# The short path of two stacked cross-attention layers: layer one in float32 on array quarters, two banks per scan and exponential, maxima placed by TensorE

**Profiler page.** One profiled execution on the slowest core, in us unless ns is written; L12 is line 12 of the kernel. 1 busy time (PEld: TensorE's weight loads), 2 busy tenths in 40 slices (PEclk: granted clock), 3 DMA queues, 4 the chain that ended last, 5 costly groups with the idle time before them and its releaser, 6 DMA issues.

```text
span 319.1 us, 7907 instructions; the slowest of 8 cores (309.1 to 319.1 us)
## 1 busy us (share of the span) xinstructions
PE 270.6 (85%) x3056; PEld 158.3 (50%) x3056; DVE 219.6 (69%) x497; ACT 167.6 (53%) x345; POOL 25.7 (8%) x34
## 2 busy tenths in 40 slices
PE   5895896987979639798969999999999899999960
PEld 1563654766878525475633444554443323445640
DVE  5474985437844326889896799999999866776041
ACT  1121044355664204338346587777786666978950
POOL 8104910000021000000100000000000000000000
PEclk9597587599969955569995899999999677999995
DMA  6999132329229840020020000000000000000001
GB/s 141 267 176 182 28 111 80 119 90 234 56 52 154 105 52 0 0 36 2 4 47 4 2 2 1 4 0 4 3 4 0 3 0 2 2 2 2 3 2 43
DMA packets 12372, 16.14 MB, mean 51 GB/s; under 512 B 4663, under 2 KB 11080, under 8 KB 12232
## 3 DMA queue, kind: packets, MB, share of 16 engines
q10 hardware_dynamic: 5440, 8.60, 13.5%
q1 hardware_dynamic: 6888, 6.96, 10.3%
HBM read 10.25 MB, written 1.49 MB: 37 GB/s over the span
## 4 chain that ended last, share of the span: by engine, by line
PE 60%; DVE 13%; DMA 8%; issue 7%; ACT 5%; ACTq 3%; POOL 1%; SPq 0%; DVEq 0%; POOLq 0%
PE s_psum L2047 18%; PE s_psum L1992 11%; DVE s_m_parts L2290 9%; PE s_psum L2022 8%; DMA s_queries<-s_m_turned 6%; PE s_psum L2014 4%; ACT s_probs L2199 3%; PE s_psum L2085 3%; PE s_psum L2104 3%; PE s_psum L2114 3%; DMA s_hT<-in_ctxT 3%; PE s_psum L1964 2%; PE s_psum L2064 2%; PE s_psum L2057 2%; PE s_psum L1937 1%
## 5 line engine op out<-in xcount | busy, mean ns | idle before, releaser
L2290 DVE TENSOR_REDUCE s_m_parts<-s_psum 128x1 f32<-128x512 f32 (+4 forms) x282 | 157.1, 612 | 31.9 <-PE s_psum L1992 30.6
L2199 ACT ACTIVATE s_probs<-s_psum 128x512 f32<-128x512 f32 (+2 forms) x266 | 136.5, 584 | 69.7 <-PE s_psum L2014 34.8
L2047 PE MATMUL s_psum<-s_probs,s_values 128*32 128x128 f32 (+3 forms) x1736 | 85.1, 321 | 2.5 <-ACT s_probs L2199 2.5
L1992 PE MATMUL s_psum<-s_keys,s_queries 48*128 48x512 bf16 (+2 forms) x320 | 64.5, 377 | 10.1 <-ACT s_probs L2199 2.7
L2047 PEld LDWEIGHTS s_psum<-s_probs,s_values 128*32 128x32 f32 (+1 forms) x1736 | 45.2, 116 | 31.8 <-issue 21.1
L2022 PE MATMUL s_psum<-s_queries,s_keys 50*128 50x256 bf16 (+3 forms) x338 | 41.9, 311 | 5.8 <-DVE s_m_parts L2290 3.2
L1992 PEld LDWEIGHTS s_psum<-s_keys,s_queries 48*128 48x128 bf16 (+1 forms) x320 | 18.7, 102 | 32.2 <-ACT s_probs L2199 10.2
L2022 PEld LDWEIGHTS s_psum<-s_queries,s_keys 50*128 50x128 bf16 (+1 forms) x338 | 12.9, 95 | 29.9 <-DVE s_m_parts L2290 11.9
L2014 PE MATMUL s_psum<-s_queries,s_keys 99*128 99x128 bf16 (+1 forms) x192 | 19.2, 246 | 5.7 <-DMA s_queries<-s_m_turned 5.7
L2187 ACT CAST s_m_turned<-s_psum 8x128 bf16<-8x128 f32 (+1 forms) x21 | 5.3, 252 | 29.0 <-PE s_psum L2000 28.9
L2014 PEld LDWEIGHTS s_psum<-s_queries,s_keys 99*128 99x128 bf16 (+1 forms) x192 | 15.2, 115 | 10.4 <-DMA s_queries<-s_m_turned 6.5
(11 more groups left out here) (105 smaller groups left out, 205.9 us busy)
## 6 DMA issues: line engine op xcount, KB each, us to landing
s_keys<-s_kp ACTq DMA_DIRECT2D x2, 1203.0 KB, 17.5
s_mask<-in_mask ACTq DMA_DIRECT2D x2, 800.5 KB, 7.0
s_w_1q<-in_w_1q ACTq DMA_DIRECT2D x2, 640.0 KB, 4.9
s_hT<-in_ctxT SPq DMA_DIRECT2D x1, 1152.0 KB, 14.1
s_keys<-s_pc_k ACTq DMA_DIRECT2D x6, 176.2 KB, 7.5
s_keys<-s_pc_k SPq DMA_DIRECT2D x6, 176.2 KB, 8.6
s_w<-in_w ACTq DMA_DIRECT2D x2, 512.0 KB, 5.9
s_kp<-s_pc_k SPq DMA_DIRECT2D x2, 300.8 KB, 8.9
```

The costliest lines, as they stand in the source:

```text
L1992: last = mm(ps[:, i * w:(i + 1) * w], q, k, start=True, stop=True)
L2047: last = mm(out_ps[32 * j:32 * j + 32, 0:job.NQ], v, probs[0:r, (FIRST_UNIT[n] + unit) % NPROB, c:c + job.NQ], start=start, stop=stop)
L2199: nc.scalar.activation(probs[0:r, unit % NPROB, 0:c], bank(step)[0:r, 0:c], ACT.Exp, scale=SCALE[job.layer]).then_inc(probs_ready, 1)
L2290: dve.tensor_reduce(largest, bank(step)[:, 0:len(heads) * w].rearrange("p (j k) -> p j k", k=w), AX.X, ALU.max)\
```

**Timings so far.**

| | before |
|---|---|
| median of 3 runs | 320.95 us |
| span of the profiled execution, slowest core | 319.1 us |
| spans of the 8 cores | 309.1 to 319.1 us |
| mean granted TensorE clock, 8 cores | 0.836 to 0.869 |
| TensorE busy | 270.6 us (85%) |
| VectorE busy | 219.6 us (69%), 497 instructions |
| ScalarE busy | 167.6 us (53%), 345 instructions |
| GpSimd busy | 25.7 us (8%) |
| bytes moved by DMA | 16.14 MB |

**Reference program.**

```python
# layer one: 256 latents x attend to 1601 context rows (only where the mask is set, which the
# inputs do for a tail behind row 1200) and to themselves; 16 heads of 16
h = concatenate([ctx, x]); q = x @ q_w + q_b; k, v = split(h @ kv_w + kv_b)
attn = softmax(where(mask, q @ k.T / 16, -inf)); a = (attn @ v) @ out_w + out_b + x
x1 = gelu(rmsnorm(a) @ w1 + b1) @ w2 + b2 + x
# layer two: 32 query heads of 8 over 8 key heads, all 1601 context rows, mask is zero
q = x1 @ Wq + bq; k = ctx @ Wk + bk; v = ctx @ Wv + bv
a = softmax(q @ k.T / sqrt(8) + mask) @ v
y = layernorm(a @ Wo + bo + x1) * gamma + beta
```

**Modification.**

- Layer one no longer splits numbers into pieces. Queries, keys and values stay float32; the four heads of a job stand at partitions 0, 32, 64 and 96, each projected by its own 16-column matmul straight into that quarter, and its scores are float32 matmuls over 17 or 18 rows. No DMA spreads them. It covers 660 keys (before 705), as six blocks of 110.
- A scan reduces two banks (2x512 or 2x330 scores) with one instruction, and an exponential covers two banks (2x512 or 2x384).
- Minus the maximum is written by VectorE at the right column, and a TensorE product with the identity adds it to the queries in PSUM; ScalarE copies that back ("place"). No DMA. In layer two GpSimd splits it in two pieces.
- The queries of layer two are laid out by 192 selection matmuls ("sel") instead of 24 DMAs.
- All jobs have 128 queries. The denominators of two jobs (layer one) or four (layer two) are handled together, with one matmul a job that turns output and denominator, one reciprocal and one product; the layer's projection runs once per half of the queries.
- Biases are added by matmuls into PSUM. RMS and standard deviation are computed on GpSimd by a power, not by ScalarE's square root.
- Each engine has an order string of its own, and PSUM banks are given by a string.

```diff
+JOBS = [(0, G, h) for h in range(QB) for G in range(L0.NG)] + [(1, G, h) for h in range(QB) for G in range(L1.NG)]
+NJOBS, N0 = len(JOBS), QB * L0.NG
+
+SCANS = {0: [(p, c) for p in range(2) for c in range(2)], 1: [(jj, c) for jj in range(2) for c in range(3)] + [(None, 3)]}
+FILLS = {0: [(t, p) for t in range(2) for p in range(2)], 1: [(t,) for t in range(7)]}
+PRODS = {0: 2, 1: 7}
...
+PE_LANES = {
+    "A": [(kind, G) for G in range(4) for kind in ("q0", "k0")], "B": [("v0", b) for b in range(3)], "C": [("k1", c) for c in range(2)],
+    "D": [("v1", c) for c in range(4)], "E": JOB_LANES["scan"], "F": [("place", n) for n in range(NJOBS)], "G": JOB_LANES["fill"],
+    "H": JOB_LANES["prod"], "I": after_norms(("norm", "back"), "row", "final"),
+    "J": [x for h in range(QB) for x in [("turned", h), ("up", h, 0), ("up", h, 1), ("down", h), ("q1", h)] + [("sel", h, b) for b in range(4)]],
+    "K": [("flag",)]}
+DVE_LANES = {
+    "A": [("k0", 0), ("k0", 2)], "C": [("k1", c) for c in range(2)], "E": JOB_LANES["scan"], "F": [("max", n) for n in range(NJOBS)],
...
+PE_ORDER = (
+    "AABEEEAAAAAAEEBFEEGGGGEECCFEEGGGEGEBFEHHGGGGEEHHEEIHHFIEGGGGEHEEFHEEIEEGFIDIGEEJEEJJGGHGFJHEJEGGFHJJJJGEEDEEEDDHEEIGEIEEFGKGGGGGGHHEGHGHGEEE"
...
+                    if kind == "split":
+                        n = a[0]
+                        whole = minus_m1[:, n % M_RING].rearrange("p r j -> p j r")
+                        pool.wait_ge(maxed, n + 1)
+                        if n >= N0 + 2:
+                            pool.wait_ge(full["place"], n - 1)
+                        i = 2 * (n - N0)
+                        pool.tensor_copy(m_pieces[:, n % 2, :, 32::64], whole).then_inc(m_split, 1)
+                        pool.wait_ge(m_split, i + 1)
+                        pool.tensor_tensor(m_pieces[:, n % 2, :, 33::64], whole, m_pieces[:, n % 2, :, 32::64], ALU.subtract).then_inc(m_split, 1)
...
-                        sp.wait_ge(m_read, n + 1)
-                        if job.layer is L0:
-                            G, qb = job.streams[0]
-                            sp.dma_start(queries0[ONES_ROW + 1:ONES_ROW + 3, 4 * G:4 * G + 4, qb * P:(qb + 1) * P].rearrange("c j (b q) -> c j b q", q=P),
-                                         m_turned[0:8, n % 2]).then_inc(m_in[n % M_RING], 16)
-                        else:
-                            for r in range(2):
-                                row, k = 64 * r + Q1_ROWS, 2 * job.ROW_JQ
-                                sp.dma_start(queries1[row:row + 2, 2 * job.G:2 * job.G + 2, job.q].rearrange("c j (b q) -> c j b q", q=P),
-                                             m_turned[k * r:k * r + k, n % 2]).then_inc(m_in[n % M_RING], 16)
-                    if kind == "flag":
...
+                    if kind == "k0":
+                        G = a[0]
+                        if G == 0:
+                            pe.wait_ge(in_tail, 16)
+                            pe.wait_ge(tail_ready, 1)
+                        ps = take(step)
+                        for c in range(2):
+                            keys = slice(c * CH0, (c + 1) * CH0)
+                            mm(ps[:, c, 0:CH0], bias0[:, 1, G], rows2[:, keys], start=True, stop=False, skip_group_check=True)
+                        for i in range(HALVES):
+                            for c in range(2):
+                                for j in range(4):
+                                    w0, k0 = H + 64 * G + L0.D * j, S_FIRST + c * CH0
+                                    last = mm(ps[32 * j:32 * j + L0.D, c, 0:CH0], w_qk0[:, i, w0:w0 + L0.D], hT[:, i, k0:k0 + CH0],
+                                              start=False, stop=(i == HALVES - 1), skip_group_check=True)
+                        last.then_inc(full["k0"], 1)
...
-                                q, k = queries0[0:ONES_ROW + 1, 4 * G + j, qb * P:(qb + 1) * P], keys0[0:ONES_ROW + 1, 4 * G + j, k0:k0 + w]
-                            else:
-                                rows_of = slice(64 * r, 64 * r + Q1_ROWS)
-                                q, k = queries1[rows_of, 2 * G + j, qb * P:(qb + 1) * P], keys1[rows_of, G, k0:k0 + w]
-                            last = mm(ps[:, i * w:(i + 1) * w], q, k, start=True, stop=True)
-                        last.then_inc(ring_full, 1)
...
+                            p, c = SCANS[0][s]
+                            ps = take(step)
+                            for r in range(2):
+                                rows = slice(32 * (2 * p + r), 32 * (2 * p + r) + L0.D + 1)
+                                last = mm(ps[:, r, 0:CH0], queries0[rows, G, q], keys0[rows, G, c * CH0:(c + 1) * CH0], start=True, stop=True)
...
+                            jj, c = SCANS[1][s]
+                            ps = take(step)
+                            heads = (0, 1) if jj is None else (jj,)
+                            for i, head in enumerate(heads):
+                                w = TAIL_ROWS if jj is None else 512
+                                for r in range(2):
+                                    rows = slice(64 * r, 64 * r + 50)
+                                    last = mm(ps[:, r, i * w:(i + 1) * w], queries1[rows, 2 * G + head, q], keys1[rows, G, c * 512:c * 512 + w],
+                                              start=True, stop=True)
...
+                            mm(ps[:, 0:P], minus_m0[:, n % 2], ident[:], start=True, stop=False)
+                            mm(ps[:, 0:P], ident[:], queries0[:, G, q], start=False, stop=True).then_inc(full["place"], 1)
+                        else:
+                            pe.wait_ge(m_split, 2 * (n - N0) + 2)
                             pe.wait_ge(made, MADE["ident_b"])
-                        pe.wait_ge(m_step, 3 * (n + 1))
-                        k = 2 * JOBS[n].NJQ
-                        mm(take(step)[0:k, 0:P], m_pieces[:, 0:k], ident_b[:], start=True, stop=True).then_inc(ring_full, 1)
+                            ps = take(step)
...
-                                last = mm(ps[0:r, j * P:(j + 1) * P], keys0[0:ONES_ROW + 3, head, k0:k0 + r],
-                                          queries0[0:ONES_ROW + 3, head, qb * P:(qb + 1) * P], start=True, stop=True)
...
+                            part, p = FILLS[0][u]
+                            for i in range(3):
+                                for r in range(2):
+                                    rows, k0 = slice(32 * (2 * p + r), 32 * (2 * p + r) + L0.D + 2), (3 * part + i) * KB0
+                                    last = mm(ps[0:KB0, r, i * P:(i + 1) * P], keys0[rows, G, k0:k0 + KB0], queries0[rows, G, q], start=True, stop=True)
+                                    if i == 2:
...
+                                if JOBS[n][0] == 0:
+                                    k, d, v = KB0, L0.D + 1, values0[:, kb, 4 * G + j]
+                                    p = probs[0:k, slots[j // 2], j % 2, i * P:(i + 1) * P]
+                                else:
+                                    k, d = L1.ROWS[kb], L1.D + 1
+                                    v, c0 = values1[0:k, kb, G], (2 * i + j % 2) * P
+                                    p = probs[0:k, slots[0], j // 2, c0:c0 + P]
+                                last = mm(out_ps[32 * j:32 * j + d], v, p, start=(kb == 0), stop=(kb == (NB0, L1.NKB)[JOBS[n][0]] - 1))
...
-                        pe.wait_ge(widened, n + 1)
-                        ps = take(step)
-                        for qb in range(len(JOBS[n].streams)):
-                            last = mm(ps[:, qb * P:(qb + 1) * P], inverse_wide[:, n % 2, 4 * qb:4 * qb + 4].rearrange("p j r -> p (j r)"), ident[:],
-                                      start=True, stop=True)
-                        last.then_inc(ring_full, 1)
...
+                            c0 = (n - first) * k
+                            last = mm(ps[:, c0:c0 + k], out_T[:, n % T_RING], pick[layer][:].rearrange("p j d -> p (j d)"), start=True, stop=True)
+                        last.then_inc(full["norm"], 1)
+                    if kind == "back":
+                        m = a[0]
+                        pe.wait_ge(att_made, m + 1)
+                        cols = slice(m % 2 * P, m % 2 * P + P)
+                        mm(take(step)[:, 0:P], att[:, m // 2 % 2, cols], ident[:], start=True, stop=True).then_inc(full["back"], 1)
+                    if kind in ("row", "final"):
...
+                        for s in range(4):
+                            for k in range(3):
+                                for r in range(2):
+                                    last = mm(ps[64 * r:64 * r + 64, s * P:(s + 1) * P], select[:, k, 4 * b + s], pc_q1[:, r, k, h * P:(h + 1) * P],
+                                              start=(k == 0), stop=(k == 2), skip_group_check=True)
+                        last.then_inc(full["sel"], 1)
...
+                        nc.scalar.activation(probs[0:k, unit % NPROB, :, 0:cols], pair(step)[0:k, :, 0:cols], ACT.Exp,
```

(81 more changed lines are left out.)

1186 lines of the change are left out of this document (540 added, 646 removed).

**Predicted.** Layer two, with VectorE and TensorE both busy, was taken to set most of the time, while layer one waits; 321 - 15 (layer two) - 18 (transfers) - 10 (earlier start) + 6 (replacements) + 10 (TensorE) = 294 us, range 268 to 316.

**Effect.** Change in run time: +16.0%.

The changed kernel takes 373.77 us, the median of 4 runs (369.63 to 380.39), against 321.18 us for the kernel before, which has a fourth run by now: 1.160 times the time before, with a 95% interval of 1.148 to 1.171. I had predicted 294 us. In some executions the cores of one die run at a lower clock and take some per cent longer; the medians hold all executions, the ratios and intervals only those without it, and a time stands without a ratio where too few of those were taken.

The account below looks back on a forecast made before the run.

Parts of the forecast that it names:

- 12 shorter: Stretch before layer two's first fill: transfers' 18 us and about 10 us earlier start, against 6 us given back and TensorE's net 10.
- TensorE pays ... net 10 us: TensorE: float32 fills cost 26 us, other added products 25 us more than before; shared denominators and projections return 15 us.
- one sum of 25 us: TensorE: projections on quarters, bias products, placing and selection together cost 25 us more than before.
- 26 us by my sum: TensorE, layer one: 192 float32 fills, two side by side, cost 96 x 0.27 = 26 us.
- the transfers' 18 us: Layer one: DMAs placing the maxima, 6% of the chain, leave it and save 18 us.
- the earlier start's 10 us: Layer one: the first scan needs no spreading by DMA, so it comes about 10 us earlier.
- The way to the other side: TensorE: float32 matmuls on quarters don't run side by side, another 35 us, giving 329 us; slower by over 1%: 0.12.
- the 15 us for layer two: Layer two: about two thirds of VectorE's saving lies there; with TensorE right behind it, 15 us counted.
- 36 predicted: VectorE: halved large reductions save some 15 us, small ones 6 us, small operations moved or shared some 15 us.
- The rival that the engines' new orders and paired banks make steps wait: Follow-up rival for the loss, whole kernel: new order and paired banks make steps wait for each other; no chance given.

**Why the prediction was wrong.**

The main cause: the change adds about 37 us of TensorE work to layer one (float32 products that use few rows of the array, those that add the biases above all), and TensorE, now full, runs much of that stage at half clock. Up to the first fill of layer two TensorE's busy time rose by 61 us (92.9 to 153.9); 37 of them are work (busy time times granted clock, 71 to 108) and 24 the lower mean clock (0.70 instead of 0.76). Some 22 us fell into time in which TensorE had been idle, and the stretch grew by the other 39 us. With the scores, the biases and the projections of layer one in one bfloat16 pass (their operands' upper halves) instead of float32, and layer two's mask loaded early, the kernel took 327.5 us instead of 373.8, and that stretch was as short as in the kernel before. The biases in one pass alone gave back 28 us. Of the 80 us between forecast and measurement, some 50 lie in that stretch (39 longer where I had 12 shorter) and some 25 behind it (10 longer where I had 15 shorter).

- **"TensorE pays ... net 10 us" was the step that failed.** That was the sum of what the float32 products add and what the shared steps give back. Busy time times clock before layer two's first fill rose by 37 us, where I had put a net of 10 on the whole kernel. What I had undersized most were the products that add biases: they use one to four rows of the array, but take as long as any product of their columns (492 ns a record for one row and 256 columns, 490 ns for 128 rows and 256 columns). They were 29 us busy, and I had put them in one sum of 25 us with the projections, the placing and the selection. In one pass the kernel was 28 us faster; about 14 us of that is work, the rest mostly less time at half clock. The fills were sized well (26 us by my sum, 29.2 us busy). The scans, which my sum didn't name, were 30.0 us busy, 25.0 before.
- **The clock was missing from the sum.** I took durations at full clock (1.08 us for sixteen products of 128 columns, four side by side) for a stage that ran at half of it for long: from 90 to 120 us TensorE was busy all of 30 us, at a granted clock of 0.50. When layer one's scores read 32 rows of their quarter instead of 17 or 18, the others being zero, the kernel took 358.2 us instead of 373.8, with no column less. And the kernel before with layer one's scores issued three times has the same work as the changed kernel up to layer two's first fill (109 and 108 us) and needed 142 us for it instead of 155, at a mean clock of 0.84 instead of 0.70. The kernel before was at half clock for part of that stage as well (mean 0.76), so the clock adds to the loss and isn't the whole of it.
- **The slack was spent twice.** I let the transfers' 18 us and the earlier start's 10 us come off the end and added TensorE's growth beside them. The transfers did leave the chain (DMA 8% before, 2% after), and the first scan starts 8 us earlier. But the waits were time in which TensorE could have taken more, and the new products filled it and went beyond. That there was such room is shown by the kernel before with layer one's scores issued three times: 38 us more work (busy time times clock), 24 us more time.
- **The way to the other side was named with a wrong reason and too small.** As the strongest way to a slower kernel I said 329 us, if the quarters didn't run side by side. They do: four score products of 330 columns took 2.57 us at half clock, while two bias products of 330 columns over the whole array took 2.53 us, also at half clock. The Trainium skill (TensorE: Matmul & The Clock Gate, The mechanism) says that matmuls at different tile positions overlap; the trace agrees. Side by side they still cost 30.0 and 29.2 us busy in scans and fills, 14.5 us more than the bfloat16 ones before.
- **VectorE was sized well and was worth less: the 15 us for layer two failed too.** Its busy time fell by 47 us (36 predicted), two banks at 1221 ns against two times 683. In the middle of layer two (180 to 210 us) it is no longer as busy as TensorE (22.2 and 29.1 us). But layer two got 10 us longer, not 15 shorter, from its first fill to the end. With the two-bank steps undone the kernel was 9.5 us slower (383.3 us), so they do help. What lengthens layer two is waiting and not a fuller engine: TensorE's busy time there rose by 1.2 us only and VectorE's and ScalarE's fell, while TensorE's idle time rose from 20.6 to 29.3 us. Its fills wait 9.1 us for a two-bank reduction to end, 3.2 us for a one-bank one before. Whether the pairing of the banks or the new order makes them wait, no run separates.
- **A second limit lay hidden.** GpSimd judges layer two's mask for 18 us before it computes layer one's norm, and the mask is loaded late. On the slowest core of the changed kernel TensorE is busy all the while and it costs nothing that the trace shows. Once TensorE was relieved it ate the saving: with the scores alone in one pass the kernel was 4 us faster only (370.2 us), with 19 us of idle time on TensorE where there had been 1. With the mask loaded early the median of the cores was 14 us shorter there (361.7 to 347.9), and with scores, biases and projections in one pass the kernel was 13 us faster (340.5 to 327.5).

The rival that the engines' new orders and paired banks make steps wait falls for layer one: TensorE is busy 153.9 of 155 us there. In layer two the waits are there, and nearly as long as the loss of 10 us; this is read from the trace, and no run took them out.

**What to carry to other kernels.**

Count TensorE's work by columns and passes, stage by stage, for every product that a change adds, the one-row bias products first; what leaves VectorE, ScalarE or a queue only pays where TensorE isn't filled by what replaces it. Read the granted clock of the stage before taking a duration from another one, and where a product fills few rows of the array and its operands have zeros beside them, try to read the whole quarter.
A saving on a full engine can come back as idle time behind the next limit, and one core that starts at half clock can hide it. Before calling a theory dead, look at the idle time, at the median of the cores, and at how long untouched instructions take.

**What the hardware showed that I had not expected.**

- TensorE at half clock while busy without a gap: on the slowest core of the changed kernel 5.00 of 5 us in each slice from 60 to 80 us and from 90 to 125 us, at 0.50 up to 125 us; on cores 0 and 1 busy 60.00 us from 60 to 120 us, at 0.50. The Trainium skill (TensorE: Matmul & The Clock Gate, What's actually happening) says that activity releases the throttle and calls the full clock the busy state; here the measurement differs, a continuously busy TensorE stayed at 1.2 GHz for over 30 us. Most of what it ran there were score products of 17 and 18 rows (32 us of 57 to 125 us) and values of 110 rows by 17 columns (11 us), beside bias products and some products over all 128 rows.
- The same score products over 32 rows, zeros in the others: mean clock of the cores 0.874 to 0.906 instead of 0.819 to 0.870. By what rule the chip weighs rows isn't shown.
- Scores of 97 to 99 rows in bfloat16, issued three times, with TensorE busy without a gap: clock 1.00 from 60 to 100 us.
- Across the cores of the changed kernel the times go with the clock: up to its first fill of layer two core 4 had a mean of 0.79 and took 355.2 us in all, core 7 had 0.69 and took 366.5 us, with the same work (108 us both). Core 2 seems to be an exception, with a mean of 0.890 and 359.4 us, but its clock record misses the first 34.6 us, in which its products took the time of half clock (4.42 us for a group that takes 2.42 at full clock). A mean clock is to be checked against the durations of known products.
